# Segment sums of layer 1: in every second group the one-hot as weights, the gathered rows in two parts as moving operand

### Which function is being tuned?

```python
# layer 1: every edge has a type r (0 or 1); the messages are computed once per node and type
msgs = relu(relu(x @ W_rel[r].T + b_rel[r]) @ W_rel[r].T + b_rel[r])[src]
agg = jax.ops.segment_sum(msgs, dst, num_segments=3125)
gates = agg @ W_ih.T + b_ih + b_hh
i, f, g, o = jnp.split(gates, 4, axis=-1)
hn = sigmoid(o) * tanh(sigmoid(i) * tanh(g))
x = x + relu(relu(hn @ W1.T + b1) @ W2.T + b2) @ W3.T + b3
```

### Which lines change?

In groups 0, 2, 4, ... 22 of layer 1 the one-hot (now f32r) is the weights of a chunk's products, and the chunk's rows are the moving operand, 256 columns wide, in two f32r parts. ScalarE writes the upper part (`split_upper`), VectorE the lower (`split_lower`), into a ring of four (`halves_sb`). The sums of such a group have nodes on partitions, so ScalarE copies them out of PSUM (`turn_out`), TensorE transposes them back (`turn_back`), and VectorE adds them one tick after the group's end. Groups 1, 3, ... 23 stay as they were. Five blocks of the MLP move by one or two ticks.

```diff
 MLP = (...
-       (8, 248), (9, 273), (14, 280), (15, 288), (10, 300), (11, 312))
+       (8, 248), (9, 275), (14, 282), (15, 290), (10, 301), (11, 313))
+SPLIT = [m for m in range(TICKS) if m // CH % 2 == 0]
+SPLIT_AT = {m: n for n, m in enumerate(SPLIT)}
...
# TensorE, products()
+                if layer and h == 0:
+                    k, n = c, SPLIT_AT[g * CH + c]
+                    pe.wait_ge(p_lo, n + 1)
+                    for u in range(2):
+                        last = pe.matmul(ps[:, 0, 0:D], ohr[:, k, :], halves_sb[:, n % 4, u * D:(u + 1) * D],
+                                         start=(c == 0 and u == 0), stop=(c == CH - 1 and u == 1),
+                                         skip_group_check=True)
+                    last.then_inc(p_mm, 1)
+                    if any(c == end - 1 for _, end in UNITS[:-1]):
+                        pe.nop(nofuse=True).then_inc(s_used, 1)
+                    return
...
# TensorE, layer1(), after the products of tick k
+                    if ordered and k % (2 * CH) == CH and k // CH <= GG:
+                        turn_back(k // CH - 1)
...
+            def turn_back(g):
+                pe.wait_ge(p_out, g // 2 + 1)
+                for h in range(2):
+                    last = pe.transpose(ps[:, 0, D + h * P:D + (h + 1) * P], turned[:, h * P:(h + 1) * P], ident)
+                last.then_inc(s_sum[0], 1)
...
# ScalarE, ahead of the other work of tick k
+            def split_upper(m):
+                n, k = SPLIT_AT[m], m % (2 * CH)
+                act.wait_ge(h_1, m + 1)
+                act.wait_ge(s_slot[k], 16 * (TURNS + m // (2 * CH) + 1))
+                if n >= 4:
+                    act.wait_ge(p_mm, n - 3)
+                act.activation(halves_sb[:, n % 4, 0:D], msg[:, k, :], ACT.Copy).then_inc(p_hi, 1)
+            def turn_out(g):
+                act.wait_ge(p_mm, (g // 2 + 1) * CH)
+                act.activation(turned[:, :], ps[:, 0, 0:D], ACT.Copy).then_inc(p_out, 1)
...
+                if k + 2 in SPLIT_AT:
+                    split_upper(k + 2)
+                if k % (2 * CH) == CH - 1 and k // CH < GG:
+                    turn_out(k // CH)
...
# VectorE
+            def split_lower(m):
+                n = SPLIT_AT[m]
+                dve.wait_ge(p_hi, n + 1)
+                dve.tensor_tensor(halves_sb[:, n % 4, D:2 * D], msg[:, m % (2 * CH), :],
+                                  halves_sb[:, n % 4, 0:D].bitcast(F32), ALU.subtract).then_inc(p_lo, 1)
...
# VectorE, layer1(), after the dense work and the MLP of tick k
-                    if k < TICKS and k % CH == CH - 1 and ordered:
+                    if ordered and k + 1 in SPLIT_AT:
+                        split_lower(k + 1)
+                    if ordered and k % CH == CH - 1 and k // CH < GG:
                         g = k // CH
-                        add(g % 2, o + g // 2, g, 1, WR * sum(t <= k for t in ADD_AT))
+                        if g % 2 == 0:
+                            dve.wait_ge(p_mm, (g // 2 + 1) * CH)
+                        else:
+                            add(1, o + g // 2, g, 1, WR * sum(t <= k for t in ADD_AT))
+                    if ordered and k % (2 * CH) == CH and k // CH <= GG:
+                        g = k // CH - 1
+                        add(0, o + g // 2, g, 1, WR * sum(t < k for t in ADD_AT))
```

More of the change, by code:

```diff
@@ L188, in build @@
             whi, wlo = (weights_later.enter_context(nc.sbuf_tensor(n, [P, DCH], F32R)) for n in ("whi", "wlo"))
+        with ExitStack() as split_rows:
+            halves_sb = split_rows.enter_context(nc.sbuf_tensor("halves_sb", [P, 4, 2 * D], F32R))
         late_sb = sb("late_sb", [P, NLATE])
+        assert LATE_COLS["wih"][0] * 4 >= 4 * 2 * D * 4
         assert 4 * NLATE >= 4 * NW1 + 4 * 480 * 4 + 4 * P * 2 + 2 * 4 * P * 4 + 2 * WR * (W + 1) * 2 + 2 * DCH * 4 + 64
@@ L221, in build @@
         onef = sb("onef", [P, 1])
+        turned = sb("turned", [P, D])
         lst = sb("lst", [P, NB, TB, 6])
@@ L288, in build @@
             msg = shared.enter_context(nc.sbuf_tensor("msg", [P, 2 * CH, D], F32))
+            with ExitStack() as exact:
+                ohr = exact.enter_context(nc.sbuf_tensor("ohr", [P, 2 * CH, P], F32R))
             oh = shared.enter_context(nc.sbuf_tensor("oh", [P, 2 * CH, P], F32))
@@ L307, in build @@
         s_used = sem("s_used")
+        p_hi, p_lo, p_mm, p_out = (sem(n) for n in ("p_hi", "p_lo", "p_mm", "p_out"))
         h_oh, h_w, h_1 = sem("h_oh"), sem("h_w"), sem("h_1")
@@ L493, in slots_free @@
                 else:
-                    wait_alone(pool, s_sum[g % 2], layer * TURNS + g // 2)
+                    if layer and g % 2 == 0:
+                        wait_alone(pool, p_mm, g // 2 * CH)
+                    else:
+                        wait_alone(pool, s_sum[g % 2], layer * TURNS + g // 2)
             def gather_all(layer, table, written):
@@ L851, in general1 @@
                 pe.wait_ge(g_add, 2 * T * G)
+                for _ in SPLIT:
+                    pe.nop(nofuse=True).then_inc(p_mm, 1)
                 layer1(False)
@@ L1094, in mlp_relu @@
                                ).then_inc(ms[done[1]], 1)
+            def split_upper(m):
[8 more added lines that the diff above has]
+                act.activation(turned[:, :], ps[:, 0, 0:D], ACT.Copy).then_inc(p_out, 1)
+            for m in range(2):
+                split_upper(m)
             for k in range(END):
+                if k + 2 in SPLIT_AT:
+                    split_upper(k + 2)
+                if k % (2 * CH) == CH - 1 and k // CH < GG:
+                    turn_out(k // CH)
                 if k in MLP_AT:
@@ L1197, in hot @@
                 g, c = divmod(m, CH)
-                to = oh if layer else ohb
+                to = (ohr if g % 2 == 0 else oh) if layer else ohb
                 dve.tensor_scalar(to[:, m % (2 * CH), :], iota[:, 0:P], ed[:, g, 2, c:c + 1].bitcast(F32), None,
@@ L1233, in add @@
                 win = nodes3[:, 0:planes, ds(base, P)]
-                dve.tensor_tensor(win, win, ps[:, h, 0:planes * P].rearrange("p (h n) -> p h n", h=planes), ALU.add
+                at = D if layer and h == 0 else 0
+                dve.tensor_tensor(win, win, ps[:, h, at:at + planes * P].rearrange("p (h n) -> p h n", h=planes), ALU.add
                                   ).then_inc(s_add[h], 1)
@@ L1607, in layer1 @@
                 bases = {}
+                if not ordered:
+                    for _ in range(TICKS):
+                        dve.nop(nofuse=True).then_inc(h_1, 1)
                 widen(wide, 2 * HALF)
@@ L1620, in layer1 @@
                         dve.wait_ge(s_sums0, 2)
+                        split_lower(0)
                     if k in BASE_AT and ordered:
```

### What did one profiled run look like?

One profiled execution on the slowest core, in us unless ns is written; L12 is line 12 of the kernel. 1 busy time (PEld: TensorE's weight loads), 2 busy tenths in 40 slices (PEclk: granted clock), 3 DMA queues, 4 the chain that ended last, 5 costly groups with the idle time before them and its releaser, 6 DMA issues.

```text
span 1015.0 us, 18684 instructions
## 1 busy us (share of the span) xinstructions
PE 864.4 (85%) x6120; PEld 783.6 (77%) x6120; DVE 621.6 (61%) x1978; ACT 514.1 (51%) x1270; POOL 639.0 (63%) x648
## 2 busy tenths in 40 slices
PE   0778999998899897596999489799999898899795
PEld 0667898887797697586999379778977897799784
DVE  7588769768667754475543564665585475565342
ACT  7668758657665753144765244244334433443131
POOL 6677777777777777150020577777777777777730
PEclk9889999999999998697999799999999999999998
DMA  9433333333333337200233447735864685467421
GB/s 331 139 102 101 104 104 105 105 102 103 104 105 104 105 105 232 114 0 27 78 130 114 148 144 226 220 105 171 245 188 118 183 247 169 129 207 218 128 77 38
DMA packets 84702, 138.90 MB, mean 137 GB/s; under 512 B 12950, under 2 KB 64256, under 8 KB 84480
## 3 DMA queue, kind: packets, MB, share of 16 engines
q0 software_dynamic: 29952, 81.83, 27.6%
q1 hardware_dynamic: 54240, 55.72, 17.4%
q10 hardware_dynamic: 416, 0.17, 0.1%
HBM read 121.36 MB, written 16.31 MB: 136 GB/s over the span
## 4 chain that ended last, share of the span: by engine, by line
PE 42%; POOL 25%; issue 11%; ACT 9%; DVE 9%; DMA 3%; DVEq 1%; POOLq 0%; ACTq 0%; SPq 0%
POOL msg L516 25%; PE ps L778 7%; PE ps L801 7%; PE ps L574 5%; PE ps L576 5%; PE ps L733 4%; PE ps L761 4%; PE ps L710 4%; ACT sel_t L1064 3%; ACT h0t L1081 2%; PE ps L826 1%; PE ps L810 1%; ACT nodes L894 1%; DMA msg<-ln_table,ed 1%; DMA msg<-message_table,ed 1%
## 5 line engine op out<-in xcount | busy, mean ns | idle before, releaser
L516 POOL DMA_INDIRECT msg<-message_table,ed x312 | 312.8, 1003 | 131.2 <-issue 91.4
L516 POOL DMA_INDIRECT msg<-ln_table,ed x286 | 277.8, 971 | 93.0 <-issue 89.8
L574 PE MATMUL ps<-oh,msg 128*128 128x128 f32 x1248 | 258.9, 290 | 51.6 <-DMA msg<-ln_table,ed 22.7
L574 PEld LDWEIGHTS ps<-oh,msg 128*128 128x128 f32 x1248 | 201.0, 194 | 70.6 <-issue 47.7
L576 PE MATMUL ps<-oh,msg 128*128 128x128 f32 x1248 | 245.2, 279 | 0.0
L576 PEld LDWEIGHTS ps<-oh,msg 128*128 128x128 f32 x1248 | 193.4, 196 | 0.0
L908 ACT ACTIVATE oh<-ohb,ew 128x128 f32<-128x128 bf16 x286 | 104.2, 389 | 23.3 <-DVE ohb L1199 23.0
L778 PE MATMUL ps<-sel_t,mhi 128*128 128x256 f32 x400 | 107.9, 303 | 6.6 <-DVE mlo L1556 6.6
L1073 ACT ACTIVATE mhi<-h0t 128x512 fp32r<-128x512 f32 x100 | 63.2, 632 | 93.3 <-PE ps L778 89.3
L1556 DVE TENSOR_TENSOR mlo<-h0t,mhi 128x512 fp32r<-128x512 f32 x100 | 69.3, 693 | 49.8 <-ACT mhi L1073 49.1
L778 PE MATMUL ps<-sel_t,mlo 128*128 128x256 f32 x400 | 99.4, 282 | 0.0
(11 more groups left out here) (160 smaller groups left out, 1760.7 us busy)
## 6 DMA issues: line engine op xcount, KB each, us to landing
h0t<-message_table SPq DMA_DIRECT2D x100, 256.0 KB, 3.8
xh<-in_x SPq DMA_DIRECT2D x10, 640.0 KB, 7.7
message_table<-h SPq DMA_DIRECT2D x8, 640.0 KB, 4.7
msg<-message_table,ed POOLq DMA_INDIRECT x312, 3.3
msg<-ln_table,ed POOLq DMA_INDIRECT x286, 2.8
layer_out<-xh SPq DMA_DIRECT2D x5, 640.0 KB, 5.6
h0t<-layer_out SPq DMA_DIRECT2D x15, 200.0 KB
out<-h0t SPq DMA_DIRECT2D x15, 200.0 KB
```

Of the source, the lines that this page charges most:

```text
L516: pool.indirect_dma_start(msg[:, k, :], None, table, bass.IndirectOffsetOnAxis(ap=ed[:, g, layer, c:c + 1], axis=0)).then_inc(s_slot[k], 16)
L574: pe.matmul(ps[:, h, 0:P], msg[:, k, 0:P], oh[:, k, :], start=(c == 0), stop=(c == CH - 1), skip_group_check=True)
```

### How fast was the old version?

| what | value |
|---|---|
| measured, median of 3 | 1021.1 us |
| the profiled execution | 1016.74 us, span 1015.0 us |
| mean granted TensorE clock | 0.957 |
| PE busy in the span | 864.4 us (85%) |
| DVE busy | 621.6 us (61%) |
| ACT busy | 514.1 us (51%) |
| POOL busy | 639.0 us (63%) |
| gathers of layer 1, first to last start | 566.5 to 974.4 us |

### What was expected?

The prediction took GpSimd's gather pace as the floor, with only TensorE's lag of about 16.5 us behind it to win: 1021.1 less 12 to 16 of lag, plus 1 to 3 on the gathers, gives 1009 us, range 1003 to 1021.

### What happened to the run time?

New time over old: 1.106, so slower.

The kernel with the change takes 1129.05 us (median of 4 runs, 1124.61 to 1132.29) beside 1021.2 us before: 1.106 times the time, 95% interval 1.1019 to 1.1102, so 108 us slower. The profiled execution took 1130.21 us.

A forecast was written before the change was run, and what follows sets the result against it.

The forecast's parts named there:

- TensorE waits for late splits and for the turned sums: Layer 1: TensorE waiting for copy, transpose and add ahead of a block's gates, and for splits behind first activations; 10 to 14 us.
- The other side: Splits finished one tick ahead, behind VectorE's dense and MLP work: 0.3 us wait per chunk, 47 us lost, 1035 us; slower 0.15.
- A split chunk takes 0.24 us instead of 0.44: TensorE's products in layer 1: 31 us saved over 156 chunks, less 5 us for 24 transposes, net 26 us.
- the lag of 16.5 us: End of layer 1: TensorE's last product ends about 16.5 us after the last gather lands; only this can be won.
- the gathers a floor: Layer 1: GpSimd's 312 gathers, 1.3 us apart, set a pace the change doesn't touch; further TensorE savings become waiting.
- The turning back: TensorE's 24 transposes in layer 1 give back 5 us; waiting for copy, transpose and add ahead of gates loses some more.
- VectorE gets 66 us of work: 156 subtractions of 0.42 us bring VectorE close to full in splitting groups, and may slow the gathers by 1 to 3 us.
- The tail of 20 us: After layer 1's last product: the last group isn't split, so the final gates and the rest stay at 20 us.

### Why was the prediction wrong?

The forecast was 1009 us, 12 us faster than before; it is 108 us slower. The main cause is the lead of one tick with which VectorE delivers the lower part of a chunk's rows. TensorE stood idle for 105.4 us ahead of the new products until that subtraction; 12.7 of them at the first product, where the kernel before waited 11.2 us for its first gather, so 92.7 are new. With the lower part three ticks ahead and the upper four, and all work the same, the kernel took 1038.87 us instead of 1129.05; with the work done but not waited for it took 1037.8. So the short lead is worth 90 of the 108 us.

Set side by side as ratios to the kernel before, the runs make a ladder: the shorter products alone 0.9906 (10 us won); the turning back and the later MLP ticks added, 0.9977 (some 7 us lost); the 312 parts written but not waited for, 1.017 (20 us lost); waited for with a lead of one tick, 1.106 (91 us lost).

Point by point:

- *TensorE waits for late splits and for the turned sums, 10 to 14 us in all.* This step failed. It priced the waits as a few around the MLP's gates, and they came in every splitting group: 92.7 us for the lower parts alone. In the first such group it is a loop: VectorE's keys of a dense build wait for TensorE's build of the same tick, the subtraction stands behind the keys, the next product behind the subtraction, the next build behind the product. One turn took 4.1 us (576.48 to 580.62), and the group has 14.6 us of the waiting. In the others the subtraction stood behind other work and waits of VectorE (in group 16 behind two multiplications of the MLP that waited 5.32 and 3.84 us for ScalarE), 4.1 to 14.2 us a group. With the subtraction moved to the head of VectorE's tick and the lead still one tick, the kernel took 1067.9 us (one run): 61 us of the loss came from what stood ahead of it.
- *The other side: 0.3 us of waiting for each of 156 chunks, 1035 us.* The mechanism was named, with a chance of 0.15 for slower, and its size was half: 92.7 / 155 = 0.60 us. Its sum doesn't come out either: 1021.1 and 47 less 26 is 1042, not 1035. The wait was put as a sum of small ones; where it closes a loop between two in-order engines it is paid as a round trip. It was also priced at TensorE's full clock. From 576 to 606 us the granted clock was 0.50 where it had been 1.00, and the build's four matmuls took 1.81 us, 1.02 at another place of the same trace. The kernel after and the one with the longer lead have the same TensorE instructions; the first is busy with them for 896.7 us, the second for 857.0.
- *A split chunk takes 0.24 us instead of 0.44, net 26 us of TensorE.* About right: without the splits TensorE was busy for 21.3 us less. The Trainium skill ("FP8 and Floating Point Precision", TensorE Precision Notes) has a true f32 product as four passes through the array. The trace agrees: 128 columns in f32 take 0.22 us, 256 in f32r 0.12, so per column 3.7 times as much.
- *Of this, up to the lag of 16.5 us is won.* Wrong by its size: the shorter products alone brought 10 us. Nor were the gathers a floor that TensorE came up to. With the splits left out and the turning back kept, the last gather started at 980.0 us (before 974.4), TensorE's last product ended at 994.9 (before 994.6), and after the start no product waited for a gather. TensorE follows a chain of exchanges with ScalarE (evictions of a build), VectorE (parts of the dense rows, adds ahead of the gates) and itself; in that run those three waits rose from 23.7 to 45.2 us, 21.5 us more, about what the products had saved.
- *The turning back: 5 us of transposes and some waiting ahead of the gates, within the slack.* It costs some 7 us of time together with the later ticks. With the splits left out, TensorE's wait for VectorE's add ahead of the gates went from 5.1 to 15.6 us.
- *VectorE gets 66 us of work, is close to full in the splitting groups, and may slow the gathers by 1 to 3 us.* It wasn't close to full with the change: over windows of 40 us it was busy for at most 27.0. With the splits done and not waited for it was for at most 32.3, and in one window of 10 us in the first splitting group for 9.6. The gathers did get slower, and by more: one took 1003 ns on average before, 1014 without the splits and 1072 with the splits done and not waited for, 18 us over 312. But all waiting for gathers in that last run was 6.6 us, and the chain that ended last has none behind 617 us, so they are not shown to be what the work costs. It costs 20 us, and which part of it does stays open. The Trainium skill ("SBUF — State Buffer", Who interferes with whom) says that a VectorE instruction with two inputs in SBUF contends with a GpSimd instruction that reads SBUF. The subtraction has two, and the last run's trace fits: of its gathers, 188 ran beside such an instruction and took 1.15 us on average (a longer gather also has more beside it), and the 60 beside no VectorE instruction took 0.96 us at most. Of these 60, 25 ran beside a ScalarE instruction, so ScalarE's work alone doesn't lengthen a gather.
- *The tail of 20 us stays.* Right: 19.3 us from the last gates to the end, before 19.0.

### What carries over to other kernels?

Where engines go through the same ticks in a fixed order, ask of every new hand-over how many ticks ahead the producer issues it, and which waits stand ahead of it in the producer's own order. If one of those is on the consumer's work of the same tick, the lead is zero: price a full round trip for every tick. Here two ticks more of lead, in the same ring of four, were worth 90 us. And a TensorE that is busy for 34 to 39 us of every 40 is not proof that TensorE's work is the bound: with half of the chunks' products cut from 0.44 to 0.24 us, 31 us in sum, and nothing else added, the time fell by 10 us.

### What did the runs show of the hardware?

The granted clock turned a scheduling fault into a larger one: it was 0.50 from 576 to 606 us, and in the same stretch 1.00 before. Only a part of this is due to the waits for the splits. Without the splits it was 0.50 from 576 to 586 us, 0.89 from 586 to 596 and 1.00 from 596 to 606; with the splits done and not waited for 0.52, 1.00 and 1.00; with a lead of three ticks 0.80, 1.00 and 1.00. So in the first 10 us it was low with the new products whether they waited or not, and in the next 20 it stayed at 0.50 only where they waited for the subtraction.

GpSimd's indirect DMAs aren't independent of what else runs: the median stayed at 0.95 us in all runs, and the mean moved, from 1003 ns to 1042 with the change and 1072 with the splits not waited for: 38, 70 and 87 of the 312 took over 1.1 us, and single ones up to 2.02 us (without the splits). In none of the seven traces did a gather of layer 1 without a VectorE instruction beside it take more than 0.97 us (413 gathers), with ScalarE at work beside it or not.
